# The order in which the SBUF tiles of a DLRM tower kernel are allocated

## The edit

The `sb(...)` lines are put in another order. Sizes, types and every instruction stay as they are. Five small tiles that TensorE doesn't read (mask, base, rows_now, rows_b, x0_tail) come first, then those that TensorE reads, each a multiple of 512 bytes long in a partition, and the rest (the gathered embeddings, x0t, ids, row numbers, biases and the last weight column, among them emb and wt3, which TensorE reads a few times) behind them.

```diff
-        ident = sb("ident", [128, 128])
         mask = sb("mask", [128, TB])
         base = sb("base", [128, GPC], i32)
+        rows_now = sb("rows_now", [128, GPC], i32)
+        rows_b = sb("rows_b", [128, GPC], i32)
+        x0_tail = sb("x0_tail", [128, F])
+
+        ident = sb("ident", [128, 128])
         w0 = sb("w0", [ZMAX, ZT, M])
         w1h = sb("w1h", [128, F * M], f32r)
         w1l = sb("w1l", [128, F * M], f32r)
         w2 = sb("w2", [128, F, M])
-        bias1 = sb("bias1", [128, H1 // 128])
-        bias2 = sb("bias2", [128, H2 // 128])
-        wt3 = sb("wt3", [128, H2 // 128])
-
-        ids_all = sb("ids_all", [128, NIDS], i32)
-        rows_all = sb("rows_all", [128, NIDS], i32)
-        rows_now = sb("rows_now", [128, GPC], i32)
-        rows_b = sb("rows_b", [128, GPC], i32)
-        emb = sb("emb", [128, GPC0, D])
-        emb_b = sb("emb_b", [128, GPC, D])
-        x0t = sb("x0t", [128, TPC, F])
-        x0_tail = sb("x0_tail", [128, F])
         x0c = sb("x0c", [F, CHUNK])
         spread = sb("spread", [ZMAX, CHUNK])
         rot = sb("rot", [128, ZT, CHUNK])
         pairs = sb("pairs", [128, NZ, CHUNK])
-
         x1h = sb("x1h", [128, CHUNK], f32r)
         x1l = sb("x1l", [128, CHUNK], f32r)
...
         diag = sb("diag", [128, TPC, TB, FP])
-
         G = sb("G", [128, FP, B])
         out0 = sb("out0", [128, B])
+
+        emb = sb("emb", [128, GPC0, D])
+        emb_b = sb("emb_b", [128, GPC, D])
+        x0t = sb("x0t", [128, TPC, F])
+        ids_all = sb("ids_all", [128, NIDS], i32)
+        rows_all = sb("rows_all", [128, NIDS], i32)
+        bias1 = sb("bias1", [128, H1 // 128])
+        bias2 = sb("bias2", [128, H2 // 128])
+        wt3 = sb("wt3", [128, H2 // 128])
```

## The program it belongs to

```python
def _L0_rec_ref(inputs, f0, f1, f2):        # inputs: (512, 39, 16)
    x0 = xk = inputs
    outs = []
    for W in [f0, f1, f2]:                  # (39*39,128), (128*39,128), (128*39,128)
        b, f, d = x0.shape
        g = xk.shape[1]
        z = jnp.einsum('bfd,bgd->bfgd', x0, xk).reshape(b, f * g, d)
        cur = jnp.einsum('bpd,pm->bmd', z, W)
        outs.append(cur)
        xk = cur
    return jnp.sum(jnp.concatenate(outs, axis=1), axis=-1)

e = jnp.stack([tbl_0[ids[:, 0]], ..., tbl_38[ids[:, 38]]], axis=1)
z = _L0_rec_ref(e, L0_rec_f0, L0_rec_f1, L0_rec_f2)
h = jnp.concatenate([z.reshape(512, -1), dense_ctx], axis=1)
h = jnp.maximum(h @ W_top1 + b_top1, 0.0)
h = jnp.maximum(h @ W_top2 + b_top2, 0.0)
return h @ W_top3
```

## The kernel as it stood

| | before |
|---|---|
| median of three runs | 662.11 us (662.06 to 666.8) |
| time of the profiled execution | 666.95 us |
| its span | 664.7 us |
| TensorE (PE), busy | 647.3 us (97%) |
| VectorE (DVE), busy | 530.2 us (80%) |
| GpSimd (POOL), busy | 484.7 us (73%) |
| ScalarE (ACT), busy | 428.5 us (64%) |
| DMA, mean over the span | 68 GB/s |
| chain of work that ended last | PE 90% |

### One profiled run, no edit

How to read it: one execution, slowest core, us unless ns; L and a number is a source line. 1 busy time by engine, 2 the same in 40 slices (tenths; PEclk the granted TensorE clock), 3 DMA queues, 4 the chain that set the end, 5 groups by cost and what they waited for, 6 DMA issues and landing times.

```text
span 664.7 us, 13095 instructions
## 1 busy us (share of the span) xinstructions
PE 647.3 (97%) x2571; PEld 474.2 (71%) x2571; DVE 530.2 (80%) x1682; ACT 428.5 (64%) x1356; POOL 484.7 (73%) x502
## 2 busy tenths in 40 slices
PE   6879999999999999999999999999999999999998
PEld 6655777777777777777777677777777777875673
DVE  3767979888787978797988878787979798876782
ACT  2634676676666767667677666676766667785661
POOL 6776687978788888878797888878887864665000
PEclk8879999999999999999999999999999999999899
DMA  6463404040221304040404022130404040200000
GB/s 215 120 172 137 133 5 140 3 128 16 86 58 43 100 12 132 12 132 3 140 3 128 16 81 63 46 97 12 132 11 133 3 140 0 83 1 0 1 0 0
DMA packets 32589, 45.44 MB, mean 68 GB/s; under 512 B 7445, under 2 KB 15689, under 8 KB 32319
## 3 DMA queue, kind: packets, MB, share of 16 engines
q1 hardware_dynamic: 27422, 43.97, 20.9%
q0 software_dynamic: 5152, 1.32, 2.4%
HBM read 42.68 MB, written 2.58 MB: 68 GB/s over the span
## 4 chain that ended last, share of the span: by engine, by line
PE 90%; DVE 2%; ACT 2%; POOL 2%; DMA 1%; issue 1%; SPq 1%; ACTq 0%; DVEq 0%
PE Y L822 22%; PE Y L824 21%; PE Y L823 21%; PE X L768 14%; PE MISC L789 5%; POOL emb L385 2%; PE Y L892 1%; PE Y L939 1%; PE Y L920 1%; PE MISC L778 1%; PE Y L922 1%; PE Y L921 1%; DVE w1l L743 1%; SPq L320 1%; PE SPREAD L892 1%
## 5 line engine op out<-in xcount | busy, mean ns | idle before, releaser
L669 DVE SCALAR_TENSOR_TENSOR accd<-Y,x0t,accd 128x128 f32<-128x128 f32 x1216 | 335.3, 343 | 57.2 <-PE Y L824 56.9
L529 ACT ACTIVATE prod<-Y,x0t 128x128 f32<-128x128 f32 x1024 | 290.8, 373 | 66.6 <-PE Y L824 65.4
L822 PE MATMUL Y<-w1h,x1h 128*128 128x512 f32 (+1 forms) x640 | 297.7, 465 | 2.3 <-DVE x1l L705 1.3
L823 PE MATMUL Y<-w1l,x1h 128*128 128x512 f32 (+1 forms) x640 | 249.7, 390 | 0.0
L824 PE MATMUL Y<-w1h,x1l 128*128 128x512 f32 (+1 forms) x640 | 249.6, 390 | 0.0
L379 POOL DMA_INDIRECT emb<-in_tables,rows_now x140 | 134.1, 958 | 34.4 <-issue 23.2
L822 PEld LDWEIGHTS Y<-w1h,x1h 128*128 128x128 f32 x640 | 121.0, 189 | 49.4 <-DVE accd L669 10.4
L823 PEld LDWEIGHTS Y<-w1l,x1h 128*128 128x128 f32 x640 | 121.5, 190 | 44.8 <-issue 18.3
L824 PEld LDWEIGHTS Y<-w1h,x1l 128*128 128x128 f32 x640 | 121.0, 189 | 25.8
L768 PE MATMUL X<-pairs,w 126*128 126x512 f32 (+1 forms) x224 | 114.9, 597 | 5.6 <-DVE pairs L629 5.6
L414 POOL TENSOR_TENSOR sum<-sum,accd 128x512 f32<-128x512 f32 x64 | 83.1, 1298 | 31.8 <-DVE accd L669 31.0
(11 more groups left out here) (105 smaller groups left out, 332.0 us busy)
## 6 DMA issues: line engine op xcount, KB each, us to landing
rot<-x_scratch SPq DMA_DIRECT2D x105, 252.0 KB
spread<-x_scratch SPq DMA_DIRECT2D x15, 252.0 KB
w<-in_w SPq DMA_DIRECT2D x1, 2496.0 KB, 11.4
emb<-in_tables,rows_now POOLq DMA_INDIRECT x140
x_scratch<-emb SPq DMA_DIRECT2D x42, 50.0 KB
rot<-x_scratch SPq DMA_DIRECT2D x7, 189.0 KB
x0c<-x_scratch SPq DMA_DIRECT2D x15, 78.0 KB
G<-in_w SPq DMA_DIRECT2D x1, 1024.0 KB, 4.9
```

The lines of the kernel that those rows point to most:

```text
L529: done = nc.scalar.activation(prod[:, par, a, i * M:(i + 1) * M], Y[(k * NG + g) % NY][:, i * M:(i + 1) * M], ACT.Copy, scale=x0t[:, k, f: ...
L669: nc.vector.scalar_tensor_tensor(out=acc, in0=src, scalar=x0t[:, k, f:f + 1], in1=other, op0=ALU.mult, op1=ALU.add).then_inc(acc_step, 1)
L822: nc.tensor.matmul(out_y, x1h[:, here], w1h[:, cols], start=True, stop=False)
L823: nc.tensor.matmul(out_y, x1h[:, here], w1l[:, cols], start=False, stop=False)
```

## Timing with the edit

New time over old: 0.9924, so faster.

The kernel with the new order takes 658.25 us (median of 20 runs, 655.84 to 666.88); the kernel before, run beside it, 662.5 us (20 runs, 661.59 to 667.46). The ratio is 0.9924, with a 95% interval of 0.9905 to 0.9942: a gain of 0.76%, about 5.0 us, between 3.8 and 6.3. The ratio goes by fast runs alone, which leaves out one of the new order (666.88 us at a granted clock of 0.974), and so it isn't the ratio of the two medians, which lie 4.25 us apart.

A forecast was written before the change was run, and what follows sets the result against it. The prediction took TensorE to bound the kernel: 662.1 us less 34 us (31 at 512 columns, 3 at 384) gives 628, plus 3 us for returning bank waits makes 631 us, between 626 and 663.

The forecast's parts named there:

- TensorE bounds the kernel, and only an operand read can change.: From 200 to 350 us TensorE is busy 150.00 of 150; the change acts only through addresses, above all TensorE's operand reads.
- The float32r products are slow by about 18 ns at 512 columns, and the float32 matmuls are not.: In TensorE's trace, float32r products take 0.233 us at 512 columns; half a float32 record takes 0.215, near the ideal 0.213.
- All of that gap, or none of it, hangs on where the tiles begin.: For TensorE's float32r products, tile starts cause the whole loss, 34 us, or none of it; the first held slightly likelier.
- the whole gap: Tile starts cause all the float32r loss: 31 plus 3 us saved, ending at 631 us; faster by over 1%: 0.52.
- no change: The gap belongs to every float32r product wherever its operands lie: 662 us; within 1%: 0.44.
- The gap grows nearly with the columns, as with a slow read stream.: Float32r products lose about 0.018 us at 512 columns and 0.016 at 384, like a slightly too slow read stream.
- Waits for free banks would give 3 us back.: With VectorE and GpSimd at 126 of about 142 us, a few bank waits return, adding 3 us to 628.
- The tiles moved behind the large ones, such as x0t, could slow VectorE.: Worse addresses push VectorE's 126 us past TensorE's 150: about 670 us with a fifth more work; slower by over 1%: 0.04.

## Afterwards

### Why the prediction was right in direction and wrong in size

The main cause of the gain (a ratio of 0.9924 with an interval of 0.9905 to 0.9942, which is 5.0 of 662.5 us): in the old order w1h and w1l, which stream through TensorE, and x1h and x1l, which are loaded as weights, begin 32 bytes past a multiple of 64, and the float32r products that read them start 232.6 ns apart at 512 columns; with all four at a multiple of 64 they start 228.8 ns apart. Over 1,690 distances behind products of 512 columns that is 5.4 us of the 6.1 us by which the profiled spans differ. With only these four tiles moved and the other large tiles left at their old starts, the kernel took 658.95 us, ratio 0.9916 (0.9892 to 0.9940), so they alone are enough. With w1h and w1l alone put back in the new order it took 665.09 us (ratio 1.0020, 0.9994 to 1.0046), with x1h and x1l alone put back 665.85 us (1.0035, 1.0017 to 1.0053): either pair undoes it all. Why a start 32 bytes past a multiple of 64 costs time is not shown.

- **TensorE bounds the kernel, and only an operand read can change.** Right: moving four operands of TensorE gives the whole gain. Before and after, TensorE is busy 150.00 of 150 us from 200 to 350 us at a clock of 1.00, with 609 and then 617 matmuls. The other engines' busy times hardly move.
- **The float32r products are slow by about 18 ns at 512 columns, and the float32 matmuls are not.** The gap was there: 232.6 ns on average before, against 213.3 ns, which is 512 columns at 2.4 GHz. The float32 matmuls indeed didn't change: 0.86 us for a pair of records of 512 columns both before and after.
- **All of that gap, or none of it, hangs on where the tiles begin.** This step failed. The prediction took the whole gap as the likelier case, priced it at 1,728 x 18 ns and 192 x 16 ns, 34 us in all, and ended at 631 us, with no change as the only other case. What the start of the tiles is worth is 3.8 ns of the mean gap of 19.3 ns at 512 columns, a fifth of it, and 1.5 ns at 384; the other 15.5 ns at 512 are there in the new order too. The measured 658.25 us lies between 626 and 663 us only because that range was drawn around both cases, so it bears neither out.
- **The gap grows nearly with the columns, as with a slow read stream.** This reading misled. The two losses, 18 ns at 512 columns and 16 at 384, are as near to one fixed loss for each product, and what stays in the new order looks like one: there, products of 384 columns start 173.1 ns apart and, from the tenth product of a stream on, those of 512 columns 227.1 ns. That is 13.1 and 13.8 ns above 384 and 512 columns at 2.4 GHz (160 and 213.3). The part that the start of the tiles is worth is larger at 512 columns than at 384.
- **Waits for free banks would give 3 us back.** The runs don't test this, since the matmuls got faster by under 2%: VectorE went from 126.03 to 126.89 us of 150.
- **The tiles moved behind the large ones, such as x0t, could slow VectorE.** They hardly did: the mean of its main step is 343 ns before and 345 ns after, and the kernel ended faster.

Where the rest of the gap comes from is not settled. With half the weight columns, a weight load took 135 ns instead of 189, but the products still started 230.3 ns apart in the new order, so a shorter weight load doesn't close it. Nor does the old order's loss belong to the streamed operand alone: with half the weights both orders had the same 230.3 ns, so the bad starts cost something only with all 128 weight columns. These two kernels ran once each.

### What to carry to other kernels

A kernel bound by float32r matmuls can gain a little for nothing from its allocation order, here 0.76%: put the small tiles where they don't push the operands off a multiple of 64 bytes, and mind the weights as well as the streamed operand, since one of them at a bad start cost all of the gain here. A multiple of 512 is not needed: with every tile 64 bytes past its place in the new order the kernel took 658.65 us. When a trace shows a gap between a matmul's distance and its ideal, don't book the whole gap to one suspect: give a part of it a case of its own, and compare two sizes first, as a loss that is nearly the same at 384 and at 512 columns, here 13.1 and 13.8 ns, speaks against a slow stream.

### What the runs showed of the hardware

- The cost of a bad start is not a sum over operands. With the streamed operand 32 bytes past a multiple of 64 the products of 512 columns started 233.0 ns apart, with the weights there 233.7, with both there 232.6, with neither 228.8. With half the weight columns the difference vanishes: 230.3 in both orders. The Trainium skill, in "TensorE: Matmul & The Clock Gate", section "Step-by-step: what each phase is for", describes two independent read ports of TensorE, one for the streamed operand and one for the weights. That costs don't add up would fit two reads side by side, of which the longer delay counts. That the difference vanishes with half the weight columns, although w1h and w1l are still at their bad start, doesn't follow from it. So these runs neither bear out nor refute the independence of the two reads, and why either one costs everything isn't shown.
- Every start in these runs is a multiple of 32, and still the products of 512 columns start 3.8 ns further apart with their operands 32 past a multiple of 64 than with them at one. The Trainium skill, in "SBUF — State Buffer", section "Specifications (TRN2)", speaks of lines of 16 bytes and of a penalty for each crossing to a new one. By lines of 16 alone the two orders would be alike, since all starts are multiples of 16; the measurement decides, and here a coarser step counts. The starts tried for these operands, past a multiple of 512, were 0 and 64 (good) and 224 and 352 (bad).
- Aligned products settle: the distances from the second to the fifth product of a stream are 230 to 235 ns in the mean, and from the tenth product on the mean is 227.1 ns with an eight-in-ten range of 226 to 227. In the old order they never settle: 232.5 ns, with a range of 228 to 238. What the aligned products still lose hardly comes from the other engines' reading: in the new order, with VectorE, ScalarE and GpSimd all busy, the median is 227 ns (441 distances), and with all three idle for most of the distance it is 228 (28). In the old order it is 232 with all three busy and 229 in the 23 distances with them mostly idle, too few to tell whether their reading adds to what the start costs.
- What is left of the gap hardly grows with the columns: 13.1 ns at 384 columns and, from the tenth product of a stream on, 13.8 at 512. The part that the start costs does: 1.5 ns at 384 columns (174.6 to 173.1), 3.8 at 512 (232.6 to 228.8).
